# PV product of a causal attention kernel over all query tiles of a key block, and a one-step TensorE loop

**Profiler page.** One profiled execution on the slowest core, in us unless ns is written; L12 is line 12 of the kernel. 1 busy time (PEld: TensorE's weight loads), 2 busy tenths in 40 slices (PEclk: granted clock), 3 DMA queues, 4 the chain that ended last, 5 costly groups with the idle time before them and its releaser, 6 DMA issues.

```text
span 1576.8 us, 67383 instructions
## 1 busy us (share of the span) xinstructions
PE 1249.7 (79%) x28156; PEld 959.5 (61%) x28156; DVE 933.9 (59%) x2231; ACT 723.8 (46%) x1497; POOL 624.2 (40%) x628
## 2 busy tenths in 40 slices
PE   4787788787877777887777878878787877779996
PEld 2666666666765666666656666666666666545553
DVE  6756556565565555565656566656555556556664
ACT  5544444444343444444444444434434444446665
POOL 3744434344343444444444443434434442211332
PEclk8888889988898898888889898889888888799999
DMA  6664555545554545555555554455544545300000
GB/s 169 156 149 113 123 115 124 126 100 123 123 122 105 120 113 124 118 126 126 121 117 120 127 122 109 112 118 126 126 114 114 124 107 122 70 1 8 13 13 20
DMA packets 123407, 168.73 MB, mean 107 GB/s; under 512 B 45841, under 2 KB 57105, under 8 KB 123153
## 3 DMA queue, kind: packets, MB, share of 16 engines
q1 hardware_dynamic: 123152, 164.68, 44.8%
HBM read 109.80 MB, written 21.23 MB: 83 GB/s over the span
## 4 chain that ended last, share of the span: by engine, by line
PE 62%; issue 19%; DVE 6%; POOL 6%; ACT 5%; SPq 1%; DMA 0%; DVEq 0%; ACTq 0%; POOLq 0%
PE ZB L571 26%; PE SPS L553 9%; PE ZB L539 7%; PE SPS L554 7%; PE ZB L580 3%; DVE SSB L921 3%; ACT RAW L1186 2%; PE ZB L737 2%; POOL QS L435 2%; POOL KL L436 1%; PE SPS L729 1%; PE ZB L721 1%; PE ZB L755 1%; POOL X L442 1%; SPq L405 1%
## 5 line engine op out<-in xcount | busy, mean ns | idle before, releaser
L571 PE MATMUL ZB<-PTZ,VR 32*64 32x128 f32 x24576 | 432.8, 282 | 194.7 <-issue 177.5
L571 PEld LDWEIGHTS ZB<-PTZ,VR 32*64 32x64 f32 x24576 | 388.1, 147 | 252.7 <-issue 247.6
L921 DVE CUSTOM_DVE_ANT_0 SSB<-SPS,MASK 128x640 f32<-128x640 f32 (+7 forms) x512 | 378.0, 742 | 254.1 <-PE SPS L554 230.0
L553 PE MATMUL SPS<-KH,QS 128*128 128x512 f32 (+2 forms) x768 | 381.9, 500 | 66.0 <-POOL KL L436 30.8
L1207 ACT ACTIVATE PRL<-SSB,NM 128x640 f32<-128x640 f32 (+3 forms) x256 | 252.3, 986 | 219.5 <-DVE NM L921 219.5
L442 POOL TENSOR_TENSOR X<-X,OT 128x512 f32 (+1 forms) x64 | 83.2, 1301 | 669.8 <-ACT OT L1217 661.3
L1207 ACT ACTIVATE PRS<-SSB,NM 128x128 f32<-128x128 f32 (+3 forms) x256 | 143.0, 559 | 444.4 <-DVE NM L921 444.1
L554 PE MATMUL SPS<-KL,QS 128*128 128x512 f32 (+2 forms) x768 | 293.5, 389 | 0.0
L860 DVE STREAM_TRANSPOSE PTZ<-PRL 128x640 f32<-128x640 f32 (+3 forms) x256 | 266.2, 1041 | 24.8 <-ACT PRL L1207 24.7
L553 PEld LDWEIGHTS SPS<-KH,QS 128*128 128x128 f32 x768 | 168.0, 219 | 151.0 <-issue 84.4
L554 PEld LDWEIGHTS SPS<-KL,QS 128*128 128x128 f32 x768 | 171.2, 223 | 48.6 <-issue 32.1
(11 more groups left out here) (158 smaller groups left out, 1045.8 us busy)
## 6 DMA issues: line engine op xcount, KB each, us to landing
VR<-v_scratch SPq DMA_DIRECT2D x256, 256.0 KB, 6.7
XTB<-xt_scratch SPq DMA_DIRECT2D x32, 512.0 KB, 4.4
KH<-KH SPq DMA_DIRECT2D x64, 256.0 KB, 3.4
KL<-KL SPq DMA_DIRECT2D x64, 256.0 KB, 4.4
v_scratch<-V SPq DMA_DIRECT2D x32, 512.0 KB, 5.2
RSB<-rcp_scratch SPq DMA_DIRECT2D x128, 128.0 KB, 3.0
WQK<-in_W_q SPq DMA_DIRECT2D x33, 64.0 KB, 3.8
WQK<-in_W_k SPq DMA_DIRECT2D x33, 64.0 KB, 3.2
```

The costliest lines, as they stand in the source:

```text
L553: pe.matmul(SP_[n % 2][:, c0:c0 + wc], QS[par][:, h, t * P:(t + 1) * P], KH[par][:, h, c0:c0 + wc], start=True, stop=False)
L571: last = pe.matmul(ZB[h * DH:(h + 1) * DH, i, c0:(g + 1) * P], VR[rows, j, kt, h * DH:(h + 1) * DH], turned_block(g, h, kt, j, rows), star ...
L921: v.tensor_tensor_reduce(out=SSB[n % 2][:, 0:w], in0=SP_[n % 2][:, 0:w], in1=MASK[:, S - w:S], scale=1.0, scalar=BIG, op0=ALU.add, op1=ALU ...
```

**Starting point.**

| what | value |
|---|---|
| median of 3 runs | 1580.55 us (1578.77 to 1596.04) |
| profiled execution | 1579.31 us, span of the profile 1576.8 us |
| busy share PE, PEld, DVE, ACT, POOL | 79%, 61%, 59%, 46%, 40% |
| chain that ended last, by engine | PE 62%, issue 19%, DVE 6%, POOL 6%, ACT 5% |
| chain, costliest line | PE ZB L571 26% |

**Reference program.**

```python
x = _layernorm(resid_stream, ln_w, ln_b)          # of an already normalised x
q, k, v = (jnp.einsum('bsd,hde->bshe', x, W) + b for W, b in ((W_q, b_q), (W_k, b_k), (W_v, b_v)))
scores = jnp.einsum('bqhe,bkhe->bhqk', q, k) * 64 ** -0.5
pattern = softmax(where(causal, scores, -inf), axis=-1)
z = jnp.einsum('bhqk,bkhe->bqhe', pattern, v)
x = x_in + jnp.einsum('bqhe,hed->bqd', z, W_o) + b_o
x = x + ffn(_layernorm(x))                        # 8 experts, top 2
```

**Change tried.** The PV product takes each key tile once, over all query tiles that attend to it: 8 key tiles in place of 4 + 8, so 256 matmuls a step in place of 384, with 256 to 32 columns in place of 128 to 32. PTZ is laid out for it (9 blocks a row), and its tiles are turned anew as PV's key tiles are done. A step's PV comes in three visits: key tiles 0 and 1, 2 and 3, 4 to 7. Since it fills all of ZB at once, the four projections and both V products of the next step come ahead of it, beside score units 0 to 5. Q's buffer, X and the Q/K weights are single; K's two buffers are picked by a register, and TensorE's loop body is one step (the other engines keep two). GpSimd splits Q's second half at the start of its own step, and all of K and Q's first half ahead of that. The sums' reciprocals go out once a step in place of twice.

```diff
-        WQK = [sb(f"WQK{i}", [P, 2, P]) for i in range(2)]
-        XTB = [sb(f"XTB{i}", [P, S]) for i in range(2)]
+        WQK, XTB = sb("WQK", [P, 2, P]), sb("XTB", [P, S])
+        XW = sb("XW", [P, S])
+        WF = sb("WF", [P, S + 2 * P], F32R)
         RAW = sb("RAW", [P, 4, CH])
-        QS = [sb(f"QS{i}", [P, 2, S], F32R) for i in range(2)]
-        KH = [sb(f"KH{i}", [P, 2, S], F32R) for i in range(2)]
-        KL = [sb(f"KL{i}", [P, 2, S], F32R) for i in range(2)]
+        QS = sb("QS", [P, 2, S], F32R)
+        KHP, KLP = (sb(name, [P, 2, 2, S], F32R) for name in ("KHP", "KLP"))
+        KH, KL = ([x[:, i] for i in range(2)] for x in (KHP, KLP))
...
+        PTZ = sb("PTZ", [P, QT * 9 * P + 2 * CH + P])
...
         def turned_of(n):
 
             t, h = n // 2, n % 2
-            g, i = t // TC, t % TC
             w = (t + 1) * P
+            r = t if h == 0 else QT - 1 - t
+            c0 = r * 9 * P + h * (r + 1) * P
+            return PTZ[:, c0:c0 + w]
+
+        def turned_block(h, kt, j, rows):
+
+
+            key = slice(kt * P + j * TR, kt * P + (j + 1) * TR)
+            step = (9 + h) * P
+            tiles = PTZ[rows, h * P:h * P + QT * step].rearrange("p (r c) -> p r c", c=step)
             if h == 0:
-                c0 = PT_BASE[g] + i * PT_ROW[g]
-            else:
-                r = TC - 1 - i
-                c0 = PT_BASE[g] + r * PT_ROW[g] + PT_LEAD[g] + r * P
-            return PTZ[:, c0:c0 + w]
-
-        def turned_block(g, h, kt, j, rows):
-
-
-            lo = max(kt - g * TC, 0)
-            key = slice(kt * P + j * TR, kt * P + (j + 1) * TR)
-            step = PT_ROW[g] + h * P
-            c0 = PT_BASE[g] + h * PT_LEAD[g]
-            tiles = PTZ[rows, c0:c0 + TC * step].rearrange("p (r c) -> p r c", c=step)
-            if h == 0:
-                return tiles[:, lo:TC, key]
-            return tiles[:, 0:TC - lo, key][:, ::-1, :]
+                return tiles[:, kt:QT, key]
+            return tiles[:, 0:QT - kt, key][:, ::-1, :]
...
+        def split_q(gp, it, s):
 
 
             h, c = s % 2, s // 2
             part = slice(c * CH, (c + 1) * CH)
-            q, k = RAW[0:DH, s, :], RAW[DH:P, s, :]
-            q_high, k_high = QS[par][0:DH, h, part], KH[par][DH:P, h, part]
+            q, high = RAW[0:DH, s, :], QS[0:DH, h, part]
+            if not (isinstance(it, int) and it == 0):
+                gp.wait_ge(qk_evac, it * 4 + s + 1)
+                gp.wait_ge(s_filled, (it - 1) * UNITS + UNITS // 2 + c * (UNITS // 2))
+                gp.nop(nofuse=True)
+                gp.tensor_copy(high, q).then_inc(q_rounded, 1)
+            gp.wait_ge(q_rounded, it * 4 + s + 1)
+            gp.tensor_tensor(QS[DH:P, h, part], q, high.bitcast(F32), ALU.subtract).then_inc(q_split, 1)
+
+        def split_k(gp, it, par, s):
+
+            h, c = s % 2, s // 2
+            part = slice(c * CH, (c + 1) * CH)
+            k, high = RAW[DH:P, s, :], KH[par][DH:P, h, part]
             gp.wait_ge(qk_evac, it * 4 + s + 1)
-            if rounds:
-                if s == 0:
-                    wait(gp, s_filled, (it - 1) * UNITS)
+            if not (isinstance(it, int) and it == 0):
                 gp.nop(nofuse=True)
-                gp.tensor_copy(q_high, q).then_inc(rounded, 1)
-                gp.tensor_copy(k_high, k).then_inc(rounded, 1)
-            gp.wait_ge(rounded, it * 8 + 2 * s + 2)
-            gp.tensor_tensor(QS[par][DH:P, h, part], q, q_high.bitcast(F32), ALU.subtract).then_inc(split_done, 1)
-            gp.tensor_tensor(KL[par][DH:P, h, part], k, k_high.bitcast(F32), ALU.subtract).then_inc(split_done, 1)
+                gp.tensor_copy(high, k).then_inc(k_rounded, 1)
+            gp.wait_ge(k_rounded, it * 4 + s + 1)
+            gp.tensor_tensor(KL[par][DH:P, h, part], k, high.bitcast(F32), ALU.subtract).then_inc(k_split, 1)
...
             def body(it, half, par, first, last):
-                if not last:
-                    split(gp, it + 1, 1 - par, 0, True)
-                    split(gp, it + 1, 1 - par, 1, True)
-                if not last:
-                    gp.wait_ge(split_done, it * 8 + 12)
+                if not first:
+                    for s in (2, 3):
+                        split_q(gp, it, s)
+                if not last:
+                    if not first:
+                        gp.wait_ge(s_filled, it * UNITS)
+                    for s in range(4):
+                        split_k(gp, it + 1, 1 - par, s)
+                    for s in (0, 1):
+                        split_q(gp, it + 1, s)
+                    gp.wait_ge(q_split, it * 4 + 6)
+                else:
+                    gp.wait_ge(q_split, STEPS * 4)
...
-                    if not last:
-                        split(gp, it + 1, 1 - par, 2 + g, True)
-                        gp.wait_ge(split_done, it * 8 + 14 + 2 * g)
...
+        def side(x, it):
+
+            if isinstance(it, int):
+                return x[:, it % 2]
+            if len(x.shape) == 4:
+                return x[:, bass.ds(it % 2, 1)].rearrange("p o a b -> p (o a) b")
+            return x[:, bass.ds(it % 2, 1)].rearrange("p o a -> p (o a)")
...
-        def pe_scores(pe, it, par, n):
+        def pe_scores(pe, it, n):
             t, h = n // 2, n % 2
             w = (t + 1) * P
+            q, kh, kl = QS[:, h, t * P:(t + 1) * P], side(KHP, it)[:, h, :], side(KLP, it)[:, h, :]
             for c0 in range(0, w, CH):
                 wc = max(min(CH, w - c0), 256)
-                pe.matmul(SP_[n % 2][:, c0:c0 + wc], QS[par][:, h, t * P:(t + 1) * P], KH[par][:, h, c0:c0 + wc], start=True, stop=False)
-                last = pe.matmul(SP_[n % 2][:, c0:c0 + wc], QS[par][:, h, t * P:(t + 1) * P], KL[par][:, h, c0:c0 + wc], start=False, stop=True)
+                pe.matmul(SP_[n % 2][:, c0:c0 + wc], q, kh[:, c0:c0 + wc], start=True, stop=False)
+                last = pe.matmul(SP_[n % 2][:, c0:c0 + wc], q, kl[:, c0:c0 + wc], start=False, stop=True)
             last.then_inc(s_filled, 1)
 
-        def pe_values(pe, it, g, blocks):
+        def pe_values(pe, it, *blocks):
 
 
             for kt in blocks:
                 if kt == 0:
-                    pe.wait_ge(turned, it * UNITS + (g + 1) * UNITS // 2)
-                    pe.wait_ge(v_early, (it + 1) * 4 * DMA)
+                    pe.wait_ge(turned, it * UNITS + UNITS)
+                    pe.wait_ge(v_early, it * (4 * DMA) + 4 * DMA)
                 if kt == TC:
-                    pe.wait_ge(v_late, (it + 1) * 4 * DMA)
-                c0 = g * P + max(kt - g * TC, 0) * TR
+                    pe.wait_ge(v_late, it * (4 * DMA) + 4 * DMA)
                 for j in range(P // TR):
                     for i in range(P // TR):
                         rows = slice(i * TR, (i + 1) * TR)
                         for h in range(2):
-                            last = pe.matmul(ZB[h * DH:(h + 1) * DH, i, c0:(g + 1) * P], VR[rows, j, kt, h * DH:(h + 1) * DH],
-                                             turned_block(g, h, kt, j, rows), start=(kt == 0 and j == 0),
-                                             stop=(kt == (g + 1) * TC - 1 and j == P // TR - 1))
-            if kt == (g + 1) * TC - 1:
-                last.then_inc(pv_done[g], 1)
+                            last = pe.matmul(ZB[h * DH:(h + 1) * DH, i, kt * TR:QT * TR], VR[rows, j, kt, h * DH:(h + 1) * DH],
+                                             turned_block(h, kt, j, rows), start=(kt == 0 and j == 0),
+                                             stop=(kt == QT - 1 and j == P // TR - 1))
+                last.then_inc(pv_done, 1)
...
-                if g == 0 and blocks[0] == 0:
-                    if last:
-                        pe.wait_ge(v_evac, it * 2 + 2)
-                    else:
-                        pe.wait_ge(qk_evac, it * 4 + 6)
-                if g == 1 and blocks[0] == 0:
-                    pe.wait_ge(zn_done, it * 2 - 1)
-                pe_values(pe, it - 1, g, blocks)
+                if blocks[0] == 0:
+                    if not last:
+                        pe.wait_ge(qk_evac, it * 4 + 8)
+                        pe.wait_ge(v_evac, it * 2 + 4)
+                    elif last:
+                        pe.wait_ge(out_copied, it * 2 - 2)
+                pe_values(pe, it - 1, *blocks)
...
             scores(0)
             qk(0)
...
             qk(1)
             if first:
                 turn_norm(pe, B - 1)
-            scores(2, 3)
-            values(0, 0, 1, 2, 3)
-            scores(4, 5)
-            values(1, 0, 1)
+            scores(2)
+            qk(2)
+            scores(3)
+            qk(3)
+            scores(4)
+            v_of(0)
+            scores(5)
+            v_of(1)
             scores(6)
-            values(1, 2, 3)
-            scores(7, 8)
-            values(1, 4, 5, 6, 7)
-            scores(9, 10)
+            values(0, 1)
+            scores(7)
+            values(2, 3)
+            scores(8, 9)
```

(287 more changed lines are left out.)

61 lines of the change are left out of this document (25 added, 36 removed).

**Predicted.** TensorE was taken to bound the attention steps, VectorE close behind; PV's 6.5 us and splitting's 1 to 2 us saved, less 5 us at the start, net some 2.8 us times 32, 90 us: 1492 us, between 1440 and 1565.

**After the run.** New time over old: 0.929, so faster.

The changed kernel takes 1474.65 us (median of four runs, 1473.12 to 1475.05) against 1586.35 us before in the same comparison: a ratio of 0.929, with a 95% interval of 0.923 to 0.935. It is faster. The span of the profile falls from 1576.8 to 1473.2 us, by 103.6 us.

A forecast was written before the change was run, and what follows sets the result against it.

The forecast's parts named there:

- a third fewer PV matmuls: PV in each step: records cut from 24576 to 16384, PV with its gaps from 19.6 to about 13 us, saving 6.5 us.
- the end of the step: After PV: stays bound by VectorE, six masks, five turns and two normalisations, about 12 us, as before.
- the gaps: Idle time on issue ahead of PV's matmuls: 6.1 us a step falls to a third or a half.
- GpSimd's splitting off the path: Splitting that ends before the first scores in every second step no longer delays them; saves 1 to 2 us a step.
- The start of the step: Before PV: all projections, V products and units 0 to 6; from 5.1 to some 10 us, 5 us lost.
- The way to the other side: Start and end each grow 2 us more, loop branches double at 2 us each; about 1625 us; slower given 0.12.

**Why the prediction was right, and where its reasons were not.**

The direction and the range were right: 1492 us was forecast, 1474.65 us measured. The main cause is only in part the one that was given. The kernel is faster because TensorE's loop body, one step long and a third shorter in PV, stays on the engine from round to round, so that its instructions need not be brought in again: 17 packets of instructions (0.28 MB) in place of 241 (3.95 MB). With the loop body alone put back to two steps, the same changed kernel moved 176 packets and took 1649.27 us, 174.6 us more and 4.3% above the kernel before. The cause that the forecast rested on, a third fewer PV matmuls, is real, some 3.8 us a step, and makes the body short; by itself it does not carry the gain. That the number came so near is in part luck: PV took some 3 us a step less than forecast, and the end of the step 4 us more.

- **What bounded PV.** The prediction read the idle time on issue ahead of PV rightly as small matmuls that were used up faster than supplied. It then took the number of matmuls as what sets everything: a third fewer were to shorten PV's busy time by 3 us a step, for weight loads and starts, and the gaps to a third or a half. The first part holds. With the matmuls cut in two again, PV took 12.9 us in a step that brought in no instructions, against 9.3 us in a step of the changed kernel. The second part does not: with the loop two steps long and the same order of work, the fewer matmuls took PV's idle time on issue only from 135.3 to 95.1 us (177.5 us in the kernel before). What removed it is the one-step loop: in the changed kernel 5.4 us are left, and PV takes 9.3 us in the step shown where about 13 us was forecast. The step that failed: the loop's length was judged only as a risk, a branch taken twice as often, and its body was not compared with what the engine keeps. TensorE's waits in the changed kernel's steps, from 60 to 1240 us (waiter and releaser: us in total, times, longest):

```profile
PE ZB L595 <- DVE PTZ L877: 151.0, 30, 5.2
...
PE SPS L570 <- DVE NM L922: 58.2, 96, 2.2
...
PE ZB L587 <- ACT V L1218: 54.4, 30, 3.7
...
PE ZB L587 <- issue: 5.4, 4, 2.1
```

- **The same matmuls with and without the supply.** The four gaps of 5.4 us lie where code runs for the first time: two in the loop's first round and two in the last step, whose code stands behind the loop. The rounds between have none. PV's third visit in the first round takes 6.68 us, and 3.23 us in the rounds that follow (chain of waits, start us, us, what):

```profile
95.89 0.38 PE ZB L587 x10
96.28 0.67 issue
96.95 1.95 PE ZB L587 x99
98.90 1.77 issue
100.68 1.89 PE ZB L587 x96
102.57 0.72 PE SPS L570
```

- **What stays and what does not.** In records of TensorE (matmuls and weight loads), a body of 1,200 stays: the changed kernel, 600 of each a step. A body of 1,712 (PV matmuls cut in two, one step) was brought in anew in about every second round, 140 packets in all; one of 2,400 (two steps) moved 176 packets, and the two steps with the cut, 3,424, moved 240; these two bring in packets in every step. The two parts of the change need each other: the short loop without the merged matmuls took 1737.02 us, the merged matmuls without the short loop 1649.27 us, neither 1878.23 us, all in the new order of work, and only both together come out below the kernel before. The Trainium skill (Runtime: NRT & Kernel Launch, Instruction fetch mechanics) gives TensorE an instruction memory of 2048 instructions, a FIFO refilled in blocks of 256, and says that "there's no instruction cache that benefits from spatial locality". The runs agree with the size as far as they bracket it (1,200 records stay, 2,400 do not; records leave out waits and branches), but a body of 1,712 stays in only about half of the rounds. They do not agree with a FIFO that would have to be refilled in every round, since the loop's 30 rounds and all the rest ran on 17 packets; there the measurement decides.

- **GpSimd's splitting off the path.** Forecast as 1 to 2 us a step. The saving was there, its cause was not. The kernel before had 2.6 to 4.7 us of idle TensorE ahead of the first score unit at eleven returns of its two-step loop, which the profile put down to GpSimd in all but one. But unit 0 does not need the split that ended then, and with the two-step loop put back the same idle place shows up again at twelve returns, 3.08 us in the step shown, with GpSimd's splits in the new order. That leaves the loop's return to a beginning that has to be brought in again. The returns of the changed kernel's loop show no such wait: 1.09 us ahead of unit 0 in the step shown, for VectorE's mask.

- **The start of the step.** Forecast at about 10 us, where it had been 5.1 us. Measured 10.0 us. Right, and for the reason given: the chain there runs over VectorE's masks and turns, then ScalarE's exponentials and its copies of V, the last of which releases PV.

- **The end of the step.** Forecast at 12 us, bound by VectorE as before; measured 16.0 us. The step that failed is the list of work without its order: VectorE normalises behind the mask of score unit 11, the output projection waits for that (5.0 us a step), and score unit 12 waits behind the output projection. With each output projection one score unit later the kernel took 1423.82 us, 51 us less, so that much of the term was a wait and not work.

- **The way to the other side.** It let the start and the end grow by 2 us more each and a branch cost 2 us each round: a step 1.5 us longer, 1625 us in all (its own terms give 2.2 us a step and some 1651 us). The start did not grow beyond its forecast, the end did by the 4 us that this rival gave to both, and the branch cost nothing that the trace shows where the body stayed. With the two-step loop put back the kernel came to 1649.27 us, but by the instructions that it brought in, which this rival does not name.

- **Left out of the sum.** The first step. Its spread of K's halves now stands behind a wait for X's single buffer, and TensorE's first score unit waits 9.55 us for it; the first output projection comes 20.8 us later. GpSimd's sums of the output bias, 9.38 us, stand in the chain of that step as well; what each of the two costs was not tried.

What stays open: the old order of work with a one-step loop was not tried, so the new order's own share is known only at a two-step loop and the full number of matmuls, some 293 us to the bad. The clock granted to TensorE differs too, 0.883 on the mean before, 0.899 after and 0.874 with the two-step loop put back; what of the times that makes was not separated.

**What to carry to other kernels.**

Look at the instruction queue's packets before costing a loop of many small instructions: if they grow with the rounds, the body is brought in anew each time, and a body short enough to stay can be worth more than the instructions it saves. Two changes that look separate, fewer instructions and a shorter loop, may pay only together. When a wait's named releaser makes something that the waiter does not need, and it comes once a round of the loop, suspect the loop's return.

**What the runs showed of the hardware.**

With the body on the engine the steps are equal: intervals of 37.5 or 37.6 us in all but the last two, against 39.9 to 44.0 us before. A body somewhat too long to stay in every round is not lost in all: with PV's matmuls cut in two and a one-step loop, steps that bring in 9 packets (51 to 53 us) and steps that bring in none (41 to 42 us) come for the most part in turn, where the same matmuls in a two-step loop take 48 to 54 us in nearly every step. In PV, stretches that have to be supplied start 3.5 to 4.0 us apart in three visits of the kernel with the two-step loop put back, while the same matmuls run in 3.23 us for the whole visit when nothing is to be brought in. A loop's return to code that is no longer there left TensorE idle for 2.6 to 3.2 us in that kernel, and the clock granted behind one such idle stretch was 0.57 of full, where it had been 1.00 ahead of it.
